# Cross-attention with a routed feed-forward: longer warm-up, V and value products earlier, clock fillers out of the score loop, two small splits

## The chip, the cores and the metric

The kernel runs on one Trainium2 chip, the same program on all 8 cores, each with its own batch element. The metric is device time in microseconds of the slowest core. Before the change it is 52.85 us, the median of three runs (52.70, 52.85, 53.12).

## The reference, cut to what matters

Each core holds x (256 tokens by 128) and a context (512 by 128). It computes a layer norm of x, cross-attention with 16 heads of 8 channels (the softmax is over the 256 queries, not over the keys), a residual sum, a second layer norm, and a feed-forward in which each token uses one of 8 experts.

```python
attn = einsum('bhnc,bhlc->bhnl', qh * scale, kh)
attn = softmax(attn, axis=2)                   # over the queries n
attn = attn / sum(attn, axis=-1)               # over the keys l
x = x + einsum('bhnl,bhlc->bhnc', attn, vh).reshape(...) @ Wo.T
top1 = argmax(x @ Wg.T)                        # one of 8 experts
h = gelu((xhat * s_e + b_e) @ w1 + bb1)        # of every expert, masked
x = x + mask * (h @ w2 + bb2)
```

## The kernel before, in words

**Units and banks.** A unit is one head and one block of 128 keys: its scores are a 128 x 256 tile (keys by queries). There are 64 units. Two units share a PSUM bank, so the score loop has 32 banks, 0 to 31, held in a ring of four (`RING`). The heads form four groups of four: banks 0 to 7 are group 0, 8 to 15 group 1, 16 to 23 group 2, 24 to 31 group 3. A group has two halves of four banks.

**One unit's way.** TensorE makes the scores (`scores`, line 715), VectorE the negated maxima of a bank (line 508), ScalarE the exponentials with their sums (line 606). After a half, VectorE takes the reciprocal sums (`reciprocal_sums`, line 449, two banks after the half's last) and GpSimd multiplies them into the values (`weigh`, line 351, writes `v_hat`). TensorE then multiplies `v_hat` with the exponentials (`values`, line 723): eight matmuls for each of the half's two jobs. The last half is weighed by VectorE in `PIECES` of 2, 2, 2, 1 and 1 units.

**What fixes the order.** Every engine executes its list in order. TensorE's list is written by hand: after `scores(m)` come the jobs that a table hangs on bank m: `PROJECT_Q1`, `PROJECT_V`, `PROJECT_Q`, `FIRST_LAYER`, `MERGE_WO` and `VALUES`. VectorE has a like table. `scores(m)` waits until bank m-4 has its exponentials. For group i it also waits for the group's keys and for one piece of `q_block`. A `values` job waits for `v_hat` of its half.

**GpSimd's list.** After the first group's work come: the parts of group 1's queries and their four `spread_heads(1)` (line 314); `split_q` (lines 324 and 326), which needs `q_all`; `weigh(0)`, `weigh(1)`; the product `w1_scaled`; the four `spread_heads(2)`, which wait for the moved queries; `weigh(2)`; the product `w1_bias`; `weigh(3)`; group 3 likewise.

**SP's list.** After the loads it moves rows from partition to partition: four DMAs of keys for group 1 (line 271), four for group 2, then four of queries for group 2 (line 265), which wait for `split_q`; then group 3 likewise.

**Fillers.** `keep_busy` issues bf16 matmuls of constants that nothing reads: 21 ahead of x (`WARMUPS`), 2 ahead of the key projection (`BUSY["keys"]`), 2 each ahead of banks 4, 5, 10, 12, 19 and 24 (`FILL`), and some in the tail.

**The tail.** After the last exponentials the output is turned, normalised and multiplied by Wo; the second norm and the routing follow; line 563 masks the hidden layer in two products of 256 columns; line 849 makes the outputs.

Of the kernel before, what the change touches and what calls it, by code (L numbers as in the profile page):

```python
# [7 lines left out]
ALU = mybir.AluOpType  # L8
# [4 lines left out]
P = 128  # L13
D = 128
N = 256
# [19 lines left out]
EB = E // HB  # L35
PIECES = (2, 2, 2, 1, 1)
SHARED = GROUPS * HALVES - 1
# [6 lines left out]

WARMUPS = 21
BUSY = {"keys": 2, "normalise": 3, "copy_o_t": 5, "rstd": 8}

FILL = {4: 2, 5: 2, 10: 2, 12: 2, 19: 2, 24: 2}
PROJECT_Q1 = 2
PROJECT_Q = 5  # L50
PROJECT_V = (6, 8)
COPY_V = 9
FIRST_LAYER = 19
COPY_W1 = 20
MERGE_WO = 23
COPY_MERGED = 24
VALUES = {(0, 0): (13, 14), (0, 1): (15, 16), (1, 0): (17, 18), (1, 1): (21, 22), (2, 0): (25, 26), (2, 1): (28, 28)}
COPY_O = 28
# [16 lines left out]
def cross_attention_moe(nc, x, query_in, key_in, value_in, ffn_in, b2_in, out):  # L75

    with ExitStack() as stack:  # L77
# [213 lines left out]
        def _(pool):  # L291
# [19 lines left out]

            def spread_heads(i):
                for j in range(TILES):
                    pool.tensor_scalar(q_block[:, i - 1, j, :], q_rows[:, i - 1, :].bitcast(F32), of_head[:, j:j + 1], 1.0,  # L314
                                       ALU.mult, ALU.mult).then_inc(s[f"q_block_ready_{i}"], 1)
# [49 lines left out]
            pool.wait_ge(s["q1_ready"], 1)  # L365
            spread_heads(1)
            split_q()
            pool.wait_ge(s["v_copied"], 1)
            pool.wait_ge(s["ones_filled"], 1)
            pool.wait_ge(s["v_hat_zeroed"], 2)  # L370
            weigh(0)
            weigh(1)
            pool.wait_ge(s["ffn_loaded"], 16)
# [18 lines left out]
        def _(dve):  # L392
# [168 lines left out]
            for a in range(HB):  # L561
                dve.wait_ge(s["gelu_done"], a + 1)
                dve.tensor_tensor(hid_m[:, a, :], hid[:, a, :], S[2][:, a * N:(a + 1) * N], ALU.mult).then_inc(  # L563
                    s["hid_masked"], 1)
            dve.wait_ge(s["y_projected"], NB)
# [63 lines left out]
        def _(pe):  # L629
# [22 lines left out]
            pe.matmul(S[1][:, 0:P], centre[:, :], wq_t[:, :], start=True, stop=True).then_inc(s["wq_centred"], 1)  # L652
            keep_busy(S[3], BUSY["keys"])
            pe.wait_ge(s["wk_rows_ready"], 1)
# [33 lines left out]
            def scores(m):  # L688
# [14 lines left out]
                if m == RING - 1:  # L703
                    pe.wait_ge(s["k_half_made"], 1)
                keep_busy(S[m % RING], FILL.get(m, 0))
                for b in range(PAIR):
# [32 lines left out]
            def first_layer():  # L739
                pe.wait_ge(s["w1_made"], 2)  # L740
                pe.wait_ge(s["q_made"], 1)
                pe.matmul(G[:, 0:E * H], centre[:, :], w1_scaled[:, :, :].rearrange("p e h -> p (e h)"),
                          start=True, stop=True)
                pe.matmul(G[:, E * H:E * H + E], centre[:, :], wg_t, start=True, stop=True)
                for a in range(HB):
                    ins = pe.matmul(G[:, E * H + E + a:E * H + E + a + 1],
                                    w1_bias[:, a * EB:(a + 1) * EB, :].rearrange("p e h -> p (e h)"), ones[:, :],
                                    start=True, stop=True)
# [21 lines left out]
            after(PROJECT_Q, project_q)  # L770
            after(FIRST_LAYER, first_layer)
            after(MERGE_WO, merge_wo)
            for (i, half), banks in VALUES.items():
# [72 lines left out]
            for a in range(HB):  # L846
                pe.wait_ge(s["hid_masked"], a + 1)
                for t in range(NB):
                    ins = pe.matmul(x2_bank(t)[:, 0:D], hid_m[:, a, t * P:(t + 1) * P], w2[:, a, :], start=False,  # L849
                                    stop=(a == HB - 1), skip_group_check=True)  # L850
                    if a == HB - 1:
                        ins.then_inc(s["y_projected"], 1)
# [51 lines left out]
```

## Time and profile before

| what | value |
|---|---|
| median of three runs | 52.85 us |
| profiled execution | 53.03 us |
| its span, slowest core (core 5) | 51.24 us (51.2 on the page) |
| spans of the eight cores | 48.3 to 51.2 us |
| PE busy | 43.5 us (85%) |
| ACT busy | 36.6 us (71%) |
| DVE busy | 33.8 us (66%) |
| POOL busy | 20.2 us (39%) |
| granted TensorE clock by core | 0.960 to 1.000 |

Times in the rows below are microseconds from the start of the core's span. PE is TensorE, DVE is VectorE, ACT is ScalarE, POOL is GpSimd, SPq is the queue of SyncE that issues DMAs. The end of a matmul is modelled, so the distance from one start to the next is the better measure of what it takes.

### The profile page before, as it was taken

How to read it: one execution, taken by the hardware profiler on the slowest of the kernel's cores; microseconds unless marked ns; L12 is line 12 of the kernel's file. 1: busy time of each engine (PE TensorE's matmuls, PEld its weight loads, DVE VectorE, ACT ScalarE, POOL GpSimd, SP SyncE). 2: the span in 40 equal slices, each digit the busy share in tenths (PEclk: the TensorE clock that was granted, in tenths of full speed). 3: DMA queues.
4: the chain of work that ended last, by engine and by line, in shares of the span. 5: the costliest groups of instructions: out<-in, count | busy, mean ns of one | idle time of the engine just before them, and what ended most of it. 6: DMA issues, size and time to landing. Idle time of an engine off the chain costs nothing.

```text
span 51.2 us, 1124 instructions; the slowest of 8 cores (48.3 to 51.2 us)
## 1 busy us (share of the span) xinstructions
PE 43.5 (85%) x339; PEld 29.6 (58%) x339; DVE 33.8 (66%) x95; ACT 36.6 (71%) x149; POOL 20.2 (39%) x50
## 2 busy tenths in 40 slices
PE   4959999996793947999999999999899989787910
PEld 4937897583574635345468375356565468556800
DVE  1017036669998999686764999997997444846020
ACT  0904250669999999999999799999999911636100
POOL 4853900699989965397101940300200000500000
PEclk9999999999999999999999999999999999999555
DMA  0593083002224422332220000000000000000011
GB/s 0 148 218 80 19 175 149 0 0 51 51 70 109 109 51 52 94 93 53 54 58 0 6 0 0 0 13 0 0 0 0 0 0 13 0 0 0 0 51 52
DMA packets 2134, 2.27 MB, mean 44 GB/s; under 512 B 456, under 2 KB 1616, under 8 KB 2128
## 3 DMA queue, kind: packets, MB, share of 16 engines
q1 hardware_dynamic: 1840, 2.06, 16.3%
q10 hardware_dynamic: 288, 0.13, 0.9%
q8 instruction: 3, 0.05, 0.4%
q14 instruction: 3, 0.02, 0.1%
HBM read 1.01 MB, written 0.13 MB: 22 GB/s over the span
## 4 chain that ended last, share of the span: by engine, by line
PE 48%; ACT 19%; issue 16%; DMA 6%; DVE 5%; POOLq 1%; POOL 1%; DVEq 0%
ACT expd L606 17%; PE o_acc L723 13%; PE scores L715 13%; DMA x_sb<-x 6%; PE scores L638 2%; PE mixed_too L849 2%; PE mixed_too L658 2%; PE scores L642 2%; PE general L638 2%; PE mixed L663 2%; PE general L849 2%; POOLq L77 1%; PE mixed L826 1%; PE scores L648 1%; DVE neg_max L508 1%
## 5 line engine op out<-in xcount | busy, mean ns | idle before, releaser
L606 ACT ACTIVATE expd<-scores,neg_max 128x256 f32<-128x256 f32 x63 | 27.3, 706 | 0.7 <-DVE neg_max L502 0.4
L606 ACT ACTIVATION_READ_ACCUMULATOR expd<-scores,neg_max 128x1 f32 x63 | 22.1, 412 | 0.0
L508 DVE TENSOR_REDUCE neg_max<-scores 128x2 f32<-128x512 f32 x31 | 20.3, 679 | 2.4 <-PE scores L715 2.2
L715 PE MATMUL scores<-q_block,k_rows 128*128 128x256 f32 x60 | 14.1, 324 | 1.5 <-DMA k_rows<-k_parts 0.8
L715 PEld LDWEIGHTS scores<-q_block,k_rows 128*128 128x128 f32 x60 | 8.9, 189 | 6.9 <-issue 6.5
L723 PE MATMUL o_acc<-expd,v_hat 128*32 128x256 f32 x128 | 10.1, 389 | 0.2 <-POOL v_hat L351 0.2
L633 PE MATMUL scores<-const-bfloat16-1.0 128*128 128x128 bf16 x48 | 5.6, 263 | 2.0 <-PEq L897 0.8
L314 POOL TENSOR_SCALAR q_block<-q_rows,key_pack 128x256 fp32r<-128x256 f32 x12 | 5.5, 478 | 3.8 <-DMA q_rows<-q_parts 3.7
L633 PEld LDWEIGHTS scores<-const-bfloat16-1.0 128*128 128x128 bf16 x48 | 4.2, 120 | 3.5 <-issue 3.1
L351 POOL TENSOR_TENSOR v_hat<-v_ones,recip_sum 128x72 f32<-128x72 f32 x7 | 2.1, 311 | 7.4 <-DVE recip_sum L449 7.0
L723 PEld LDWEIGHTS o_acc<-expd,v_hat 128*32 128x32 f32 x128 | 3.0, 108 | 2.8 <-POOL v_hat L351 0.4
L389 POOL TENSOR_TENSOR rstd<-var,minus_half 128x2 f32<-128x2 f32 x1 | 0.7, 704 | 7.5 <-DVE var L542 7.5
L333 POOL TENSOR_SCALAR q_block<-q_rows,key_pack 128x256 fp32r<-128x256 f32 x4 | 1.9, 478 | 3.1 <-DVE q_rows L422 3.1
L398 DVE BATCH_NORM_STATS2 stats<-x_sb 128x6 f32<-128x128 f32 x2 | 0.5, 285 | 2.7 <-DMA x_sb<-x 2.7
L572 ACT ACT_TABLE_LOAD x1 | 1.3, 1283 | 1.2 <-PEq L897 1.2
L579 ACT ACTIVATE x_t<-scores 128x256 f32<-128x256 f32 x1 | 0.4, 385 | 1.8 <-PE scores L648 1.8
L411 DVE SCALAR_TENSOR_TENSOR k_rows<-k_hi,key_pack,scores 128x256 fp32r<-128x256 f32 x1 | 0.5, 481 | 1.7 <-ACT k_hi L576 1.7
L615 ACT ACTIVATE hid_raw<-scores 128x256 f32<-128x256 f32 x2 | 0.8, 385 | 1.1 <-PE scores L820 1.1
L344 POOL TENSOR_TENSOR k_parts<-k_all,k_parts 128x256 fp32r<-128x256 f32 x2 | 1.4, 734 | 0.0
L624 ACT ACTIVATE y_sb<-mixed_too 128x128 f32<-128x128 f32 x1 | 0.3, 277 | 1.5 <-PE mixed_too L849 1.5
L849 PE MATMUL mixed_too<-ffn_pack,hid_m 128*128 128x128 f32 x4 | 1.1, 374 | 0.3 <-DVE hid_m L563 0.3
L576 ACT ACTIVATE k_hi<-general 128x256 fp32r<-128x256 f32 x1 | 0.4, 385 | 1.3 <-PE general L638 1.3
(151 smaller groups left out, 69.4 us busy)
## 6 DMA issues: line engine op xcount, KB each, us to landing
k_rows<-k_parts SPq DMA_DIRECT2D x12, 64.0 KB, 2.0
ffn_pack<-ffn_in SPq DMA_DIRECT2D x1, 401.0 KB, 3.1
q_rows<-q_parts SPq DMA_DIRECT2D x8, 32.0 KB, 1.9
key_pack<-key_in SPq DMA_DIRECT2D x1, 197.5 KB, 2.9
x_sb<-x SPq DMA_DIRECT2D x1, 128.0 KB, 2.9
key_pack<-key_in SPq DMA_DIRECT2D x1, 128.0 KB, 3.9
wq_t<-query_in ACTq DMA_DIRECT2D x1, 64.0 KB, 3.1
wv_t<-value_in SPq DMA_DIRECT2D x1, 64.0 KB, 3.7
```

Source lines behind the costliest of these rows:

```text
L314: pool.tensor_scalar(q_block[:, i - 1, j, :], q_rows[:, i - 1, :].bitcast(F32), of_head[:, j:j + 1], 1.0, ALU.mult, ALU.mult).then_inc(s[f ...
L333: pool.tensor_scalar(q0_block[:, j, :], q0_rows[:, :].bitcast(F32), of_head0[:, j:j + 1], 1.0, ALU.mult, ALU.mult).then_inc(s["q_block_rea ...
L344: pool.tensor_tensor(k_parts[:, 1, KEY_HALVES[n]], k_all[:, KEY_HALVES[n]], k_parts[:, 0, KEY_HALVES[n]].bitcast(F32), ALU.subtract).then_ ...
L351: pool.tensor_tensor(v_hat[:, half_units(i, half), slot(i)].rearrange("p (j b) c -> p j b c", b=PAIR), v_ones[:, half * PAIR:(half + 1) * ...
L508: dve.tensor_reduce(neg_max[:, m * PAIR:(m + 1) * PAIR], S[m % RING][:, :].rearrange("p (b n) -> p b n", b=PAIR), AX.X, ALU.max, negate=Tr ...
L572: act.activation(warm[:, :], zero[:, :], ACT.Exp)
L606: act.activation(expd[:, u, :], scores_of(u), ACT.Exp, bias=neg_max[:, u:u + 1], scale=1.0, accum_out=sum_of(u)).then_inc(s["exps_done"], 1)
L633: pe.matmul(bank[:, 0:P], busy, busy, start=True, stop=True)
L638: pe.matmul((S[2], G)[n][:, 0:L // 2], wk_rows[:, :], ctx_t[:, KEY_HALVES[n]], start=True, stop=True).then_inc(s["k0_projected"], 1)
L715: ins = pe.matmul(scores_of(m * PAIR + b), k, q, start=True, stop=True)
L723: return pe.matmul(O[j * ROWS:(j + 1) * ROWS, 0:N], v_hat[:, u, :], expd[:, u, :], start=(l == 0 and i in (0, PACKED)), stop=(l == LB - 1 ...
L849: ins = pe.matmul(x2_bank(t)[:, 0:D], hid_m[:, a, t * P:(t + 1) * P], w2[:, a, :], start=False, stop=(a == HB - 1), skip_group_check=True)
```

## The change

Nothing is computed in another way; the order and the fillers differ. The 21 warm-up fillers become 28, and the fillers ahead of the key projection and in the score loop go. The two halves of the V projection move from banks 6 and 8 to 3 and 5, and the copy of V from bank 9 to bank 6. The full query projection moves from bank 5 to bank 7; its product on VectorE comes one bank later. The value products start after bank 9 instead of 13, and those of group 1's first half come after banks 15 and 16 instead of 17 and 18. On GpSimd, `weigh(0)` goes between the second and third `spread_heads(1)`, and `split_q` after the fourth. The first layer's bias part becomes a job of its own. The first mask product is made in two halves of 128 columns, and the last half's pieces are 4, 2, 1 and 1.

```diff
-PIECES = (2, 2, 2, 1, 1)
+PIECES = (4, 2, 1, 1)
...
-WARMUPS = 21
-BUSY = {"keys": 2, "normalise": 3, "copy_o_t": 5, "rstd": 8}
-
-FILL = {4: 2, 5: 2, 10: 2, 12: 2, 19: 2, 24: 2}
+WARMUPS = 28
+BUSY = {"normalise": 3, "copy_o_t": 5, "rstd": 8}
+
 PROJECT_Q1 = 2
-PROJECT_Q = 5
-PROJECT_V = (6, 8)
-COPY_V = 9
-FIRST_LAYER = 19
-COPY_W1 = 20
+PROJECT_V = (3, 5)
+COPY_V = 6
+PROJECT_Q = 7
+FIRST_LAYER = 18
+FIRST_BIAS = 20
+COPY_W1 = 21
...
-VALUES = {(0, 0): (13, 14), (0, 1): (15, 16), (1, 0): (17, 18), (1, 1): (21, 22), (2, 0): (25, 26), (2, 1): (28, 28)}
+VALUES = {(0, 0): (9, 10), (0, 1): (12, 13), (1, 0): (15, 16), (1, 1): (19, 21), (2, 0): (24, 25), (2, 1): (28, 28)}
...
-            spread_heads(1)
-            split_q()
+            spread_heads(1, range(0, PAIR))
             pool.wait_ge(s["v_copied"], 1)
             pool.wait_ge(s["ones_filled"], 1)
             pool.wait_ge(s["v_hat_zeroed"], 2)
             weigh(0)
+            spread_heads(1, range(PAIR, TILES))
+            split_q()
             weigh(1)
...
-                dve.tensor_tensor(hid_m[:, a, :], hid[:, a, :], S[2][:, a * N:(a + 1) * N], ALU.mult).then_inc(
-                    s["hid_masked"], 1)
+                for cols in ((slice(0, P), slice(P, N)) if a == 0 else (slice(0, N),)):
+                    dve.tensor_tensor(hid_m[:, a, cols], hid[:, a, cols], S[2][:, a * N + cols.start:a * N + cols.stop],
+                                      ALU.mult).then_inc(s["hid_masked"], 1)
...
-            keep_busy(S[3], BUSY["keys"])
...
-                keep_busy(S[m % RING], FILL.get(m, 0))
...
             def first_layer():
-                pe.wait_ge(s["w1_made"], 2)
+                pe.wait_ge(s["w1_made"], 1)
...
+            def first_bias():
+                pe.wait_ge(s["w1_made"], 2)
...
             for a in range(HB):
-                pe.wait_ge(s["hid_masked"], a + 1)
                 for t in range(NB):
+                    pe.wait_ge(s["hid_masked"], (t if a == 0 else NB) + 1)
```

## Rows read from the trace of the kernel before

**Rows 1.** The list of cores: span and mean granted TensorE clock.

```profile
core 2: 49.6 us, clock 0.983
core 5: 51.2 us, clock 0.963
```

**Rows 2.** Timeline of core 5, ScalarE: start, duration, what, idle before.

```profile
11.12 0.48 ACT L606 ACTIVATE expd<-scores,neg_max 128x256 f32<-128x256 f32 x1 [0.39 <-DVE neg_max L502]
...
15.74 0.63 ACT L606 ACTIVATE expd<-scores,neg_max 128x256 f32<-128x256 f32 x1
...
16.15 0.65 ACT L606 ACTIVATE expd<-scores,neg_max 128x256 f32<-128x256 f32 x1
...
38.02 0.80 ACT L606 ACTIVATE expd<-scores,neg_max 128x256 f32<-128x256 f32 x1
...
38.47 0.80 ACT L606 ACTIVATE expd<-scores,neg_max 128x256 f32<-128x256 f32 x1
...
39.39 1.28 ACT L609 ACT_TABLE_LOAD   x1
```

**Rows 3.** The chain in order of time, core 5: start, length, what.

```profile
23.04 0.43 PE scores L715 x2
23.47 0.57 PE o_acc L723 x8
```

**Rows 4.** Timeline of core 5, TensorE: the fillers, x, the late keys, bank 8.

```profile
0.76 2.40 PE L633 MATMUL scores<-const-bfloat16-1.0 128*128 128x128 bf16 x21 [0.76 <-PEq L897]
3.69 0.69 PE L648 MATMUL scores<-ident_logits,x_sb 128*128 128x128 f32 x2 [0.53 <-DMA x_sb<-x]
...
5.05 1.22 PE L638 MATMUL scores<-key_pack,wk_rows 128*128 128x256 f32 x2
...
9.48 0.83 PE L642 MATMUL mixed<-key_pack 128*128 128x256 f32 x2
...
16.16 0.47 PE L715 MATMUL scores<-q_block,k_rows 128*128 128x256 f32 x2 [0.82 <-DMA k_rows<-k_parts]
```

**Rows 5.** Timelines of core 2: TensorE, then ScalarE, then VectorE.

```profile
3.27 0.69 PE L648 MATMUL scores<-ident_logits,x_sb 128*128 128x128 f32 x2
...
6.50 0.80 PE L663 MATMUL mixed<-x_t,wq_rows 128*128 128x256 f32 x2
...
15.37 0.47 PE L715 MATMUL scores<-q_block,k_rows 128*128 128x256 f32 x2 [1.55 <-ACT expd L606]
...
9.60 0.47 ACT L606 ACTIVATE expd<-scores,neg_max 128x256 f32<-128x256 f32 x1 [0.58 <-DVE neg_max L502]
...
38.35 1.28 ACT L609 ACT_TABLE_LOAD   x1
...
15.88 1.37 DVE L508 TENSOR_REDUCE neg_max<-scores 128x2 f32<-128x512 f32 x2 [0.95 <-PE scores L715]
```

**Rows 6.** Timelines of core 7: TensorE, then ScalarE.

```profile
3.17 0.69 PE L648 MATMUL scores<-ident_logits,x_sb 128*128 128x128 f32 x2
...
8.47 0.47 ACT L606 ACTIVATE expd<-scores,neg_max 128x256 f32<-128x256 f32 x1 [0.63 <-DVE neg_max L502]
```

**Rows 7.** Timelines of core 5: GpSimd, then the DMA queue of SyncE.

```profile
17.10 0.40 POOL L324 CAST q_parts<-q_all 128x256 fp32r<-128x256 f32 x1
...
21.32 1.84 POOL L314 TENSOR_SCALAR q_block<-q_rows,key_pack 128x256 fp32r<-128x256 f32 x4 [1.45 <-DMA q_rows<-q_parts]
23.12 0.31 POOL L351 TENSOR_TENSOR v_hat<-v_ones,recip_sum 128x72 f32<-128x72 f32 x1
...
17.52 2.36 SPq L265 DMA_DIRECT2D q_rows<-q_parts  x4
```

**Rows 8.** The same two places on core 4: DMA queue, then GpSimd.

```profile
16.24 3.33 SPq L265 DMA_DIRECT2D q_rows<-q_parts  x4
...
22.79 0.31 POOL L351 TENSOR_TENSOR v_hat<-v_ones,recip_sum 128x72 f32<-128x72 f32 x1
```

**Rows 9.** Busy time from 12 to 44 us of core 5: stretch, TensorE, granted clock, DMA.

```profile
12.00:44.00 32.00, 28.95 (x249) 1.00 0.14 35
```

More of the change, by code:

```diff
@@ L310, in _, with spread_heads @@
             pool.memset(v_hat[:, UNITS // 2:, :], 0.0).then_inc(s["v_hat_zeroed"], 1)
-            def spread_heads(i):
-                for j in range(TILES):
+            def spread_heads(i, heads=range(TILES)):
+                for j in heads:
                     pool.tensor_scalar(q_block[:, i - 1, j, :], q_rows[:, i - 1, :].bitcast(F32), of_head[:, j:j + 1], 1.0,
@@ L771, in _ @@
             after(FIRST_LAYER, first_layer)
+            after(FIRST_BIAS, first_bias)
             after(MERGE_WO, merge_wo)
```

## The prediction, made before the changed kernel was run

> **What bounds the kernel now.** I read the list of cores first, since the time is that of the slowest. Core 5 takes 51.24 us and core 2 takes 49.6 [rows 1]. The profiled execution took 53.03 us, 1.79 more than its span and 0.18 above the median of the runs, so I sum spans and add 1.8.
>
> The chain of waits in order of time shows who hands on to whom (one bank and one value job of it are in [rows 3]), the timelines of single engines show when. There are three stages.
>
> *Start.* On core 5 the first exponential comes at 11.12 [rows 2], on core 2 at 9.60 [rows 5], on core 7 at 8.47 [rows 6]. x differs by 0.5 us at most; the rest is TensorE's clock. A pair of 256-column matmuls lasts 1.22 us at 5.05 on core 5, at the 1.2 GHz level, and 0.47 at 16.16 [rows 4], at the 2.4 GHz level. The pairs that lie between mark the rise: 0.83 at 9.48 on core 5 [rows 4], 0.80 at 6.50 on core 2 [rows 5]. TensorE had stood still for 0.53 us ahead of x on core 5 [rows 4] and not measurably on core 2.
>
> *Score stage.* From 11.12 to the table load at 39.39 core 5 takes 28.27 us [rows 2]. An exponential takes 0.41 (15.74 to 16.15) and one of the last six 0.45 (38.02 to 38.47). Of the 27.36 us between the first start and the last, 57 x 0.41 + 6 x 0.45 = 26.1 are work; so ScalarE starves for some 1.3 us, mostly behind TensorE, which needs 0.43 for a bank's scores and 0.57 for a value job [rows 3], 1.00 against ScalarE's 0.82.
>
> *Tail.* From the table load to the end: 11.85 us on core 5 [rows 1, 2], 11.25 on core 2 [rows 1, 5]. Core 5's last output matmuls again ran at 1.2 GHz; that costs 0.6.
>
> **The start after.** 21 fillers take 2.40 with the last one's modelled end [rows 4], so one takes 0.105 (2.1 / 20, if that end is 0.3) to 0.114 (2.40 / 21); 28 from 0.76 end at 3.7 to 3.95, and I take 3.7. Where x comes as on core 5, that costs nothing; where it comes as on cores 2 and 7, the transposes wait 0.4 to 0.5 [rows 5, 6]. So a core that is warm early has its first exponential at 3.7 + 5.3 = 9.0 (core 7: 3.17 to 8.47 is 5.3 [rows 6]). The hole before x is closed, so I expect the rise no later than on core 2, about 6.9. That core starts at 9.60 + 0.15 = 9.75: it begins 0.43 later [rows 5], but less of its work falls into the slow part, and half of the shift is lost there. Gain on the slowest core: 11.12 - 9.75 = 1.4; bounds nothing and 2.1. The two key fillers end as `wk_rows` comes; dropping them gains nothing.
>
> **Score stage after.** Without fillers, with V early and value jobs from bank 9, TensorE is done with banks 8 to 15 and four value jobs 8 x 0.43 + 4 x 0.57 = 5.7 us after bank 8 starts. That part is a gain; the copy of V no longer stands behind bank 9's maxima.
>
> Then comes the job that I take to decide: the first value job of half (1, 0) now stands after bank 15, ahead of bank 16's scores. It needs `weigh(2)`, and on GpSimd `weigh(2)` still comes after all four `spread_heads(2)`, which wait for the moved queries. Those come later than before, since `q_all` is now made after bank 8's maxima, and bank 8 waits for its moved keys. Counting from bank 8's start:
> - its maxima start 0.51 later (15.37 to 15.88) and take 0.68 (half of 1.37) [rows 5]; the product `q_all` takes 0.41 (no row of its own: I take an exponential-sized 0.41, bounds 0.3 and 0.5); the cast 0.40 and 0.03 to the issue: 2.03
> - issue of the first query move to `v_hat`: 17.52 to 23.12 + 0.31 = 23.43, so 5.91 [rows 7]. On core 4 it is 16.24 to 23.10 = 6.86, a late landing [rows 8]; core 1 and core 2 are like it, five cores like core 5
> - TensorE takes it 0.04 later, 0.57 for the job, then bank 16; from a bank's start to its exponential 0.51 + 0.73 = 1.24
>
> Bank 16's first exponential comes 2.03 + 5.91 + 0.61 + 1.24 = 9.8 us after bank 8's start. ScalarE would want it at 1.24 + 16 x 0.41 = 7.8. So it starves for 2.0 us, and TensorE stands still for 7.94 - 5.7 = 2.2. Behind the waiting job are bank 16 and all later ones; for 16 there are no scores, so no maxima either.
>
> From there to the table load: 28 x 0.41 + 3 x 0.45 + 0.92 (38.47 to 39.39) = 13.75, and 0.55 of starving that stays (bank 17 comes behind a value job, bank 22 behind `COPY_W1`): 14.3. The whole from bank 8 to the table load is 24.1. Bank 8 starts 5.77 after the first exponential (9.60 to 15.37 [rows 5]; its keys' moves set it).
>
> The other edits: four slower exponentials instead of six, 2 x 0.04 = 0.08, counted above. `split_q` shifted also shifts group 3's moves, 0.6 us; their landing is covered, as ScalarE is 2 us late by then. The split first layer changes places by one bank. The mask in halves: 512 columns take VectorE 0.68 [rows 5], so 128 fewer may start the first output 0.17 earlier, and a fourth instruction costs about as much; the last output waits for all of them: nothing, bounds -0.17 and +0.1.
>
> **Sum.** Core with a late rise: 9.75 + 5.77 + 24.1 + 11.25 = 50.9. Early: 9.0 + 29.9 + 11.25 = 50.1. A late landing now lies on the path: +0.95 (three cores of eight); a tail at the low clock +0.6 (cores 5 and 7 of eight). The slowest of eight draws one of these on a rather late core: 51.5. Against 51.24 that is +0.3: **53.3 us**, 0.9% over the median. On one and the same core: -1.4 (start), -1.3 + 0.55 (starving), -0.1, +2.0 (the new wait) and some +0.5 for the slowest of eight landings.
>
> **Rivals.**
> 1. *The wait is not there, or is hidden.* It vanishes if `v_hat` of half (1, 0) is ready at bank 8 + 5.9 instead of 7.9, so that bank 16 is in time; each 0.1 us of that gives 0.1. Then the stage shrinks by 2.0, and the slowest core ends at 49.2: **51.0 us**. For it: five cores land evenly and `weigh(2)` is short. Against it: the 1.8 us of `spread_heads(2)` and 3.8 of moves are in [rows 7] as they are, and nothing in the change shortens them.
> 2. *The clock rises no earlier on the worst core.* First exponential at 11.12, bank 8 at 16.16 [rows 4], + 24.1 + 11.85 = 52.1: **53.9 us**. For it: a hole of about 0.4 us stays where the two key fillers were, and core 2 rose only at 6.9 without a hole ahead of x.
> 3. *The clock falls in the new hole.* TensorE then meets bank 16 at 1.2 GHz, where a bank and a value job take 2.0 instead of 1.0. At the start of core 5 the low clock held from 5.05 to about 9.9 [rows 4]; half of such a stretch is 1.2 to 2.4 us of work, some 1.5 after slack: **54.8 us**. Against it: from 12 to 44 us the granted clock is 1.00, the 2.4 GHz level [rows 9], although core 2 stood still for 1.55 us ahead of bank 8 [rows 5]; that hole was shorter than 2.2, and fillers stood near it. The Trainium skill (TensorE: Matmul & The Clock Gate, section A second HAM failure mode: psum-queue depth-cycling) says that frequent short pauses while a stream cycles through PSUM banks can make the clock swing between its levels. By that rule the fillers' removal alone would bring this rival; the trace before, with pauses at nearly every bank and 1.00 throughout, does not show it.
>
> **Chances.** Forecast 0.50 (52.6 to 54.0 by itself, from the bounds above), rival 1 0.20 (with what lies between it and the forecast), rival 2 0.15, rival 3 0.15. A measurement of this kernel can't tell less than about 1% from no change, here 52.32 to 53.38. Faster: 0.19 of rival 1 and 0.03 of the forecast, 0.22. Same: 0.24 of the forecast, 0.04 of the others, 0.28. Slower: 0.50. The range 51.6 to 54.9 leaves out about 0.14 below and 0.06 above.
>
> **What the profile after would show.** First exponentials within 9.0 to 9.8 on all cores (wrong if one is at 11). TensorE idle for about 2.2 us ahead of a value job, put down to `v_hat` of GpSimd, seven or eight banks after bank 8; ScalarE idle for about 2 us right after bank 15 and little before. Query moves issued 2.0 us after bank 8's start. Granted clock 1.00 through the score stage. If the value job after bank 15 finds its `v_hat` ready, the forecast falls, and the time is nearer 51.

## The result, and the profile after

The changed kernel takes 55.67 us, the median of ten runs (54.42 to 56.51), beside 53.12 of the kernel before in ten runs (52.69 to 53.46). The ratio is 1.0252 with the 95% interval [1.0143, 1.0362], but it counts only the two fastest runs of the new kernel, 54.42 and 54.49, since in the others cores with a lower clock took longer, which the change itself causes in good part, as will be seen. The ratio of the two medians is 1.048. The kernel is slower: its fastest run of ten takes longer than the slowest of the ten before. The profiled execution took 54.42 us, of which 52.5 are the span of the slowest core, core 1.

The list of cores of the changed kernel (span, mean granted TensorE clock):

```profile
...
core 1: 52.5 us, clock 0.965
...
core 4: 50.9 us, clock 0.954
...
```

The eight spans lay between 48.3 and 51.2 us and lie between 50.9 and 52.5 now. The start is better on the three cores that were late (their first exponentials came at 9.60, 10.46 and 11.12 and come at 8.94, 9.48 and 9.13), and up to 0.35 later on the other five. Something after it costs all of them. On the page, the slices of the span and the costliest groups (count | busy, mean ns | idle before, released by):

```profile
PE   4995798897639997005999999979989998978810
...
PEclk9999999999999999999557999999999999999998
...
L608 ACT ACTIVATE expd<-scores,neg_max 128x256 f32<-128x256 f32 x63 | 27.3, 574 | 4.3 <-DVE neg_max L509 3.7
...
L723 PE MATMUL o_acc<-expd,v_hat 128*32 128x256 f32 x128 | 10.5, 404 | 3.8 <-POOL v_hat L351 3.8
```

The same lines of the page of the kernel before:

```profile
PE   4959999996793947999999999999899989787910
...
PEclk9999999999999999999999999999999999999555
...
L606 ACT ACTIVATE expd<-scores,neg_max 128x256 f32<-128x256 f32 x63 | 27.3, 706 | 0.7 <-DVE neg_max L502 0.4
...
L723 PE MATMUL o_acc<-expd,v_hat 128*32 128x256 f32 x128 | 10.1, 389 | 0.2 <-POOL v_hat L351 0.2
```

TensorE has two slices of nothing now (they lie in its idle time from 20.7 to 24.3 us), and right behind them the granted clock is 5, 5, 7 tenths for three slices. Value jobs waited 3.8 us in all for `v_hat` of GpSimd, where they waited 0.2 before, and nearly all of it in one place. The idle time ahead of the exponentials is 4.3 us, where it was 0.7.

The chain in order of time on core 1, from bank 8's scores to the value job behind bank 15 (start, length, what):

```profile
15.24 0.49 PE scores L715 x2
...
15.75 0.69 DVE neg_max L509
16.44 0.34 DVE q_all L434
...
16.83 0.41 POOL q_parts L324
...
17.26 0.51 SPq L265
...
18.43 1.64 SPq L265
...
20.11 1.86 DMA q_rows<-q_parts
...
22.13 1.84 POOL q_block L314 x4
23.97 0.28 POOL v_hat L351
...
24.29 0.64 PE o_acc L723 x8
```

This is the forecast's chain, link by link. From bank 8's start to the first query move it takes 17.26 - 15.24 = 2.02 us (2.03 forecast). From there to the last landing it takes 4.71 (3.64 where the moves land evenly), since SP's third move is held for 1.64 where the others take 0.51 and 0.58; then come 1.84 for the four `spread_heads(2)`, and `weigh(2)`. TensorE's timeline of the same core (start, duration, what, idle before):

```profile
19.94 0.75 PE L715 MATMUL scores<-q_block,k_rows 128*128 128x256 f32 x4
24.29 0.64 PE L723 MATMUL o_acc<-expd,v_hat 128*32 128x256 f32 x8 [3.60 <-POOL v_hat L351]
24.86 0.74 PE L715 MATMUL scores<-q_block,k_rows 128*128 128x256 f32 x2
25.53 1.08 PE L723 MATMUL o_acc<-expd,v_hat 128*32 128x256 f32 x8
26.54 1.22 PE L715 MATMUL scores<-q_block,k_rows 128*128 128x256 f32 x4
```

The same core by stretches (length, busy time and instructions of PE, PEld, DVE, ACT and POOL, then PEclk, DMA share, GB/s):

```profile
20.70:24.30 3.60, 0.01 (x1) 0.01 (x2) 1.07 (x2) 2.78 (x14) 2.17 (x6) 1.00 0.37 91
24.30:28.40 4.10, 4.10 (x25) 2.49 (x26) 1.71 (x4) 1.26 (x5) 0.65 (x2) 0.58 0.12 32
28.40:44.00 15.60, 14.87 (x134) 8.99 (x132) 13.12 (x38) 14.37 (x63) 3.05 (x9) 1.00 0.01 2
```

TensorE stands still for 3.60 us; before, its longest idle time in the stage was the one ahead of bank 8, 1.55 in [rows 5]. The job behind it still runs at 2.4 GHz (0.57 to the next start); the one at 25.53 takes 1.01 to the next start, at the 1.2 GHz level, and the clock is back before 28.4. ScalarE had starved 3.2 us ahead of its 33rd exponential and starves 0.9 more ahead of its 35th. Starving means here and below the time from one exponential's start to the next, less the 0.41 that one takes; the idle time that the views give is up to 0.4 shorter (2.88 for the 3.2).

Cores 3, 4 and 5 lost the clock elsewhere, behind the hole ahead of bank 8 (a hole is a stretch in which TensorE stands still). Core 4, TensorE's timeline, then one stretch:

```profile
14.89 0.92 PE L715 MATMUL scores<-q_block,k_rows 128*128 128x256 f32 x4 [1.09 <-ACT expd L608]
15.74 1.08 PE L723 MATMUL o_acc<-expd,v_hat 128*32 128x256 f32 x8
16.75 0.80 PE L715 MATMUL scores<-q_block,k_rows 128*128 128x256 f32 x2
```

```profile
15.00:18.60 3.60, 3.60 (x23) 1.47 (x23) 2.42 (x5) 3.31 (x15) 3.16 (x8) 0.57 0.30 71
```

The view puts this hole down to an exponential, but what ends it is the fourth key move, issued on this core at 12.82 and landed 1.98 later, 0.09 ahead of the scores. All eight cores lost the clock once or twice: behind bank 8's hole on cores 2 to 6, behind the new hole on cores 0, 1, 2, 6 and 7. In the table, F is the first exponential's start and "stage" runs from there to the last one's start.

| cores | clock low near | F | stage | before, stage |
|---|---|---|---|---|
| 3, 4, 5 | 15 us | 9.09 to 9.16 | 29.4 to 29.6 | 27.4 to 28.1 on all cores |
| 0, 1, 7 | 24 us | 8.82 to 9.48 | 30.8 to 31.0 | |
| 2, 6 | both | 8.94 | 30.9, 30.7 | |

### The profile page after: what moved, and what is told of

It reads as the page before. It is cut to its first block, busy times and chain, and to the rows that moved or that the text cites. A ratio compares the mean times of both kernels' runs of the same rounds, so it can differ in the third digit from the quotient of the medians.

```text
span 52.5 us, 1109 instructions; the slowest of 8 cores (50.9 to 52.5 us)
## 1 busy us (share of the span) xinstructions
PE 41.5 (79%) x332; PEld 28.3 (54%) x332; DVE 33.5 (64%) x94; ACT 36.7 (70%) x149; POOL 20.1 (38%) x50
## 3 DMA queue, kind: packets, MB, share of 16 engines
HBM read 1.01 MB, written 0.13 MB: 22 GB/s over the span
## 4 chain that ended last, share of the span: by engine, by line
ACT 26%; issue 18%; PE 16%; DMA 11%; DVE 11%; SPq 6%; POOL 5%; POOLq 1%; DVEq 0%
ACT expd L608 23%; DMA key_pack<-key_in 8%; PE scores L715 5%; SPq L265 5%; PE o_acc L723 5%; DVE neg_max L509 4%; DMA q_rows<-q_parts 4%; POOL q_block L314 3%; PE mixed_too L853 2%; POOLq L77 1%; PE scores L640 1%; PE mixed L830 1%; POOL v_hat L351 1%; ACT hid L623 1%; DVE q_rows L423 1%
## 5 line engine op out<-in xcount | busy, mean ns | idle before, releaser
L608 ACT ACTIVATE expd<-scores,neg_max 128x256 f32<-128x256 f32 x63 | 27.3, 574 | 4.3 <-DVE neg_max L509 3.7
L608 ACT ACTIVATION_READ_ACCUMULATOR expd<-scores,neg_max 128x1 f32 x63 | 17.4, 278 | 0.0
L715 PEld LDWEIGHTS scores<-q_block,k_rows 128*128 128x128 f32 x60 | 9.4, 200 | 8.1 <-issue 7.8
L351 POOL TENSOR_TENSOR v_hat<-v_ones,recip_sum 128x72 f32<-128x72 f32 x7 | 2.2, 310 | 10.5 <-DVE recip_sum L450 10.5
L635 PE MATMUL scores<-const-bfloat16-1.0 128*128 128x128 bf16 x41 | 4.2, 281 | 0.8 <-PEq L901 0.8
L685 PE MATMUL o_acc<-wv_t,key_pack 128*128 128x128 f32 x8 | 1.3, 284 | 0.2 <-ACT expd L608 0.2
L640 PE MATMUL scores<-key_pack,wk_rows 128*128 128x256 f32 x2 | 0.7, 432 | 0.9 <-ACT wk_rows L583 0.9
```

The lines of the kernel that those rows point to most:

```text
L351: pool.tensor_tensor(v_hat[:, half_units(i, half), slot(i)].rearrange("p (j b) c -> p j b c", b=PAIR), v_ones[:, half * PAIR:(half + 1) * ...
L608: act.activation(expd[:, u, :], scores_of(u), ACT.Exp, bias=neg_max[:, u:u + 1], scale=1.0, accum_out=sum_of(u)).then_inc(s["exps_done"], 1)
L635: pe.matmul(bank[:, 0:P], busy, busy, start=True, stop=True)
L715: ins = pe.matmul(scores_of(m * PAIR + b), k, q, start=True, stop=True)
```

## The experiments

The theory was: the value job behind bank 15 makes all later banks wait for `weigh(2)`, and TensorE, standing still there and ahead of bank 8, loses its clock on top. The rivals: the fall comes from the missing fillers alone, or the start's new warm-up brings it. Versions marked "+ after" are edits of the changed kernel, "+ before" of the one before. Spans and stages are from the profiled executions.

### Value jobs where they were (+ after)

```diff
-VALUES = {(0, 0): (9, 10), (0, 1): (12, 13), (1, 0): (15, 16), ...
+VALUES = {(0, 0): (9, 10), (0, 1): (12, 13), (1, 0): (17, 18), ...
```

> The changed kernel with one edit undone: the value jobs of half (1, 0) go back from banks 15 and 16 to banks 17 and 18; no fillers are put back. If the waiting job is the cost (my theory), the idle time of ScalarE just before the 33rd exponential falls from the 1.5 to 3.2 us of the changed kernel to under 1 us, since bank 16 then waits only for the first piece of its queries; the clock no longer falls between 20 and 28 us, and the time is 52.3 to 53.2 us. If the missing fillers are the cost (rival), the clock still falls in the score stage on all cores, the job's place hardly matters, and the time stays at 54 to 55.7.

55.56 us (54.05 to 57.7, six runs), no gain. The wait did go: ScalarE starved 0 to 1.1 us ahead of the 33rd exponential. But the clock fell on every core, near 15 us on cores 1, 2, 5, 6 and 7 and near 24 on 0, 3 and 4, on the last two for twice as long as in the changed kernel; those two had the longest spans, 53.1 and 53.8. A hole stayed, though: TensorE still stood still for 0.7 to 2.0 us ahead of bank 16, and the three cores whose clock fell near 24 are the three with 1.75 or more. So taking the wait for `v_hat` away gains nothing while the clock falls, and the fall does not need the value job's place.

### Fillers in the two holes (+ after), run twice

```diff
+HOLES = {8: 20, 15: 36}
...
             for m in range(BANKS):
+                if m == 8:
+                    pe.wait_ge(s["exps_done"], PAIR * (m + 1 - RING))
+                    keep_busy(S[m % RING], HOLES[m])
                 scores(m)
+                if m == 15:
+                    pe.wait_ge(s["exps_done"], PAIR * (m + 2 - RING))
+                    keep_busy(S[(m + 1) % RING], HOLES[m])
```

> The changed kernel with all its orders, and fillers put into the two places where TensorE stands still: 20 ahead of bank 8's waits and 36 after bank 15's scores, ahead of the waiting value job. It separates the wait from the clock. My theory (wait and clock both cost): the granted clock stays at 1.00 from 6 to 44 us on every core, the idle time before the 33rd exponential stays near 2.0 us, those before the 21st, 23rd and 35th shrink to under 0.4, and the time is about 53.3 (52.9 to 53.8), the sum of the blind prediction without its clock rival. Rival (the clock is all of it): the time is 52.3 or less. Rival (the fillers only delay the matmuls behind them): 54.4 or more.

53.89 us (53.72 to 201.36, four runs) beside 52.63. In the profiled execution the cores 0 to 3 took four times as long (see the last section); the cores 4 to 7 had spans of 49.7 to 50.4 and the clock at 1.00 through the stage. So I ran the same kernel again.

> The changed kernel with fillers in both holes, once more, since only one die of the first look was undisturbed. There ScalarE was idle 1.9 to 2.3 us before the 33rd exponential and nowhere else for long, at a granted clock of 1.00. Theory: the same on all cores, spans 49.7 to 51, time 53.0 to 53.8, so the wait by itself costs about 0.5 to 1 us against the kernel before and the clock's falls the rest of the change's 2.5. Rival (the die was lucky): falls of the clock on several cores and 54 or more.

52.79 us (52.22 to 53.79, ten runs), ratio 0.9952 [0.9891, 1.0013], a little under the 53.0 to 53.8 that was expected. The ten fall into six of 52.2 to 52.8 and four of 53.6 to 53.8; the profiled one, 53.79, is of the four, and one of its cores had its first exponential only at 11.2. The granted clock is 1.00 through the stage on all eight cores. ScalarE starves 1.91 to 2.33 us ahead of the 33rd exponential and 0.17 ahead of the 35th. On core 3, TensorE, then GpSimd:

```profile
20.44 2.29 PE L636 MATMUL scores<-const-bfloat16-1.0 128*128 128x128 bf16 x36 [0.29 <-ACT expd L609]
22.70 0.64 PE L724 MATMUL o_acc<-expd,v_hat 128*32 128x256 f32 x8
...
20.53 1.84 POOL L315 TENSOR_SCALAR q_block<-q_rows,key_pack 128x256 fp32r<-128x256 f32 x4 [2.18 <-DMA q_rows<-q_parts]
22.34 0.31 POOL L352 TENSOR_TENSOR v_hat<-v_ones,recip_sum 128x72 f32<-128x72 f32 x1
```

The value job starts 0.05 after `weigh(2)` ends (22.34 + 0.31 = 22.65): it is `v_hat` that it waits for, not the fillers. The stage is 28.5 to 29.0. This is the changed kernel with the clock held and the wait left in, and its query moves landed evenly, in 3.64 to 4.04 us. So the 2.9 us between its median and the changed kernel's 55.67 are the clock and the late landing together, and what the wait costs is still in it. (The even landing goes with the fillers ahead of bank 8 as well; the last section says how.)

### The start alone (+ before)

```diff
-WARMUPS = 21
+WARMUPS = 28
...
-            keep_busy(S[3], BUSY["keys"])
```

> The kernel before with the start of the change alone: 28 fillers ahead of x and none ahead of the key projection. If the longer warm-up is what brings the clock up earlier, all cores have their first exponential between 8.8 and 9.7 us (before: 8.5 to 11.1), and the time is 52.2 us (51.8 to 52.6). If the earlier rise is chance or depends on something else of the change, a core at 10.5 us or later shows, and the time is 52.8 to 53.4. If early cores' delay ahead of x decides, it is 53.4 or more.

53.39 us (52.9 to 54.12, five runs), ratio 1.0185 [1.0051, 1.032]: slower, where a gain was expected. The first exponentials did come early, at 8.6 to 9.7 on all cores. But on seven cores the last query move landed 4.9 to 5.5 us after the first was issued, so that ScalarE starved 0.3 to 0.9 ahead of the 33rd exponential, and the clock fell on core 0 near 24 us and on core 7 near 15. The early start is real and is lost again behind it. As for the rival, the new start alone brought a fall on two cores, not on eight.

### One value job early (+ before)

```diff
-VALUES = {(0, 0): (13, 14), (0, 1): (15, 16), (1, 0): (17, 18), ...
+VALUES = {(0, 0): (13, 14), (0, 1): (15, 16), (1, 0): (15, 16), ...
```

> The kernel before with nothing but the value jobs of half (1, 0) moved from banks 17 and 18 to 15 and 16; its fillers stay. My theory: the job then waits for GpSimd's v_hat, bank 16 comes about 1 us later, ScalarE is idle for 0.9 to 1.2 us before the 33rd exponential, part of which is won back from the idle times that it has behind TensorE later; time 53.4 to 54.0. Should the clock fall in that shorter hole in spite of the fillers, up to 55. Rival (the place of the job is harmless): within 0.5% of before, 53.1.

53.37 us (53.0 to 55.23, five runs), ratio 1.019 [1.0007, 1.0373]. Core 0, TensorE, then ScalarE:

```profile
22.19 0.64 PE L723 MATMUL o_acc<-expd,v_hat 128*32 128x256 f32 x8 [1.04 <-POOL v_hat L351]
...
24.03 0.47 ACT L606 ACTIVATE expd<-scores,neg_max 128x256 f32<-128x256 f32 x1 [0.81 <-DVE neg_max L508]
```

That one edit makes the wait: TensorE idles 1.04 ahead of the job. I read the cores 0 to 3 alone, as the granted clock of the others was 0.81 in two stretches of 9 to 10 us each. There ScalarE starves 1.05 to 1.13 us ahead of its 33rd exponential, as expected (0.9 to 1.2), and some of the later starving vanishes in return: the stage is 28.2 to 28.5 beside 27.4 to 28.1. The wait alone is worth some 0.5 us of the stage on this kernel, not 2; it is also shorter here than in the changed kernel.

### `weigh(2)` first (+ after)

```diff
-            spread_moved(2)
             weigh(2)
+            spread_moved(2)
```

> The changed kernel with one move on GpSimd: weigh(2) goes ahead of the four spread_heads(2), so that v_hat of half (1, 0) is ready near 21 us and no value job waits; no fillers. Theory (the clock costs more than the wait): the idle time before the 33rd exponential falls under 1 us where the clock is up, yet the granted clock still falls to 0.50 for one stretch on every core, near 15 us or near 24 us, as in the run with the jobs at banks 17 and 18; the time is 53.3 to 55. Rival (the wait is the cause, also of the falls): clock 1.00 after 20 us everywhere, time 52.5 or less.

52.05 us (51.42 to 54.16, four runs) beside 52.96, ratio 0.9774 [0.9645, 0.9904]; 53.3 to 55 was expected. GpSimd on core 0:

```profile
19.46 0.31 POOL L351 TENSOR_TENSOR v_hat<-v_ones,recip_sum 128x72 f32<-128x72 f32 x1 [1.50 <-DVE recip_sum L450]
20.94 1.84 POOL L314 TENSOR_SCALAR q_block<-q_rows,key_pack 128x256 fp32r<-128x256 f32 x4 [1.17 <-DMA q_rows<-q_parts]
```

`v_hat` is ready before the queries land. ScalarE's starving ahead of the 33rd exponential falls to between 0 and 1.3 us, what is left being bank 16's own wait for its first `q_block`. The clock still fell near 15 us on cores 2, 4, 5 and 6 and near 23 on 1 and 7, and the spans sort by it: 48.1 and 49.0 without a fall, 49.1 to 49.6 with the early one, 50.7 and 50.8 with the late one. I had expected a fall on every core, and two had none; and I had overpriced the falls, of which only the late one shows fully in the end.

### `weigh(2)` first and fillers in the holes (+ after), run twice

```diff
+HOLES = {8: 20, 16: 10}
...
-            spread_moved(2)
             weigh(2)
+            spread_moved(2)
...
             for m in range(BANKS):
+                if m in HOLES:
+                    pe.wait_ge(s["exps_done"], PAIR * (m + 1 - RING))
+                    keep_busy(S[m % RING], HOLES[m])
                 scores(m)
```

> As the run before, with 20 fillers ahead of bank 8's waits and 10 ahead of bank 16's. Theory: neither wait nor fall is left. First exponentials 8.8 to 9.8 us, granted clock 1.00 from 7 to 44 us, from the first exponential to the last 27.0 to 27.8 us; the time is 51.0 to 52.0, less than both kernels. Rival (the early start or the late query moves spoil it anyway): 52.6 or more.

50.9 us (50.26 to 51.73, four runs) beside 52.96, ratio 0.9595 [0.9425, 0.9766]. Spans are 47.9 to 49.0, the clock is 1.00 from 7 to 44 us on all cores, and the stage is 26.7 to 26.95 (27.0 to 27.8 expected), with 26.1 of it the exponentials' own work by the prediction's count. The gain over the version above is not the clock's alone: the query moves land 3.64 to 4.01 us after the first issue here, 4.43 to 5.02 there.

> The run with weigh(2) first and both holes filled, once more, in more rounds and beside the others on one chip: 50.3 to 51.3, 3 to 5% under the kernel before. Rival (its first result was luck with late landings of the query moves): 52 or more.

51.07 us (50.43 to 52.17, six runs), ratio 0.9542 [0.9496, 0.9588].

### The hole ahead of bank 8 alone (+ after)

```diff
-HOLES = {8: 20, 16: 10}
+HOLES = {8: 20}
```

(The diff is against the version above.)

> Weigh(2) first and 20 fillers ahead of bank 8's waits only, none ahead of bank 16's. Theory: the falls near 15 us stay away; near 23 us the clock falls on two of eight cores, as it did with no fillers at all, so the time lies between 50.9 and 52.1, near 51.8. Rival (the fillers ahead of bank 8 are enough): 50.9, clock 1.00 from 7 to 44 us on every core.

50.58 us (50.43 to 51.64, four runs), ratio 0.9545 [0.9499, 0.9591]. On core 0, TensorE, and the granted clock of that core over the stage:

```profile
13.43 1.35 PE L636 MATMUL scores<-const-bfloat16-1.0 128*128 128x128 bf16 x20
14.67 0.83 PE L716 MATMUL scores<-q_block,k_rows 128*128 128x256 f32 x4
...
20.18 0.64 PE L724 MATMUL o_acc<-expd,v_hat 128*32 128x256 f32 x8
21.99 0.47 PE L716 MATMUL scores<-q_block,k_rows 128*128 128x256 f32 x2 [1.16 <-POOL q_block L315]
```

```profile
7.00:44.00 37.00, 33.40 (x300) 21.52 (x298) 30.16 (x81) 32.31 (x140) 16.16 (x36) 1.00 0.15 38
```

The clock holds on all eight cores. The hole ahead of bank 16 stays open for 1.16 us on core 0, where the query moves landed late; on the other seven they landed evenly and it is 0.46 us or less, where the version without any fillers had 1.64 and 1.69 us on the two cores that lost the clock near 23. So this version doesn't show that a long hole there does no harm; it shows that filling bank 8's leaves a short one. I had expected 51.8 with falls near 23; the rival, that closing bank 8's hole is enough, is right. The two versions can't be told apart (0.9595 and 0.9542 beside 0.9545), and both beat both kernels.

### The old fillers back (+ after)

```diff
+FILL = {4: 2, 5: 2, 10: 2, 12: 2, 19: 2, 24: 2}
-BUSY = {"normalise": 3, ...
+BUSY = {"keys": 2, "normalise": 3, ...
```

(With the two `keep_busy` calls that go with them.)

> The changed kernel with the fillers of the kernel before put back where they were: 2 ahead of the key projection and 2 each ahead of the scores of banks 4, 5, 10, 12, 19 and 24, that is behind their waits. Theory: the hole ahead of bank 16 is as long as before them, 2 us, so the clock still falls near 24 us on most cores; the falls near 15 us may go. Time 53.8 to 55. Rival (these 14 fillers are what held the clock): 1.00 through the stage on all cores and 53.3, as with the holes filled.

55.46 us (55.37 to 55.66, four runs) beside 52.96, more than the 53.8 to 55 expected. All fourteen fillers that the change took out are in again, and the clock still fell on all eight cores: near 15 us on 1, 3 and 4, near 24 on the others. On core 5 the low stretch was the longest, behind a value job that had waited 2.75 us for `v_hat`; the stretch from 24 to 31 us:

```profile
24.00:31.00 7.00, 7.00 (x42) 3.94 (x37) 2.74 (x5) 3.39 (x15) 2.46 (x6) 0.53 0.07 19
```

So the missing fillers are not the cause. Fillers inside the holes held the clock, and these beside them did not; whether twenty in one place beside a hole would have held it, no run shows. This version also gives the clock its price: its query moves landed in 3.66 to 4.20 us on seven cores, nearly as in the version with both holes filled, and it has the same wait for `v_hat`, yet it takes 55.46 us and that one 52.79 on the same chip. So most of these 2.7 us are the clock's.

### Four fillers ahead of the key projection (+ the best version)

```diff
+            keep_busy(S[3], 4)
             pe.wait_ge(s["wk_rows_ready"], 1)
```

> The run with weigh(2) first and both holes filled, and 4 more fillers ahead of the key projection, where TensorE stood still for 0.5 to 1.0 us. Theory (that hole decides how late the clock rises on the slowest core): the first exponentials come within 8.6 to 9.4 us on all cores (there: 8.6 to 9.8), and the time is 50.3 to 50.8. Rival (the rise does not depend on 4 fillers): a core at 9.7 or later again, 50.7 to 51.2. Rival (they delay the projection): 51.2 or more.

52.99 us (52.53 to 53.46, ten runs), ratio 1.0003 [0.9958, 1.0047], where 50.3 to 50.8 was expected: four fillers in a place where TensorE waits anyway cost the whole gain of 4%. The first exponentials were at 8.8 to 9.9 as before, but bank 8's keys landed at 15.8 to 17.7 instead of 14.3 to 15.4. On core 4 everything up to there is equal to 0.02 us in both versions, the issue of the fourth key move too (12.60 and 12.61). It lands 3.30 us later here and 1.98 in the best version. TensorE there:

```profile
13.45 1.35 PE L636 MATMUL scores<-const-bfloat16-1.0 128*128 128x128 bf16 x20
15.99 0.71 PE L717 MATMUL scores<-q_block,k_rows 128*128 128x256 f32 x4 [1.20 <-issue]
```

and the transfers of the same core from 13.5 to 15.0 us, by queue (packets, MB, share of 16 engines), then by issue (median us to landing):

```profile
q1 hardware_dynamic: 109, 0.13, 37.6%
q8 instruction: 1, 0.02, 3.9%
issues: line engine op xcount, KB each, median us to landing
k_rows<-k_parts SPq DMA_DIRECT2D x2, 64.0 KB, 2.8
```

One packet of instructions, 16 KB, starts at 13.89 and lasts 0.93 us. In the best version the stretch from 12 to 16 us, with all six of these moves, has none:

```profile
q1 hardware_dynamic: 224, 0.32, 34.3%
...
k_rows<-k_parts SPq DMA_DIRECT2D x6, 64.0 KB, 2.0
```

there the packet comes at 16.28, behind the moves that bank 8 waits for. It is so on all eight cores: with the four fillers the packet starts at 13.7 to 14.9 us and the fourth key move takes 3.3 to 4.1; without them it starts at 15.7 to 17.4, and on seven cores a later key move, which bank 8 does not wait for, takes the delay. Bank 8's fillers end before its keys land here, so a hole of 1.2 to 2.0 us is left behind them. On seven cores the clock held in spite of it; on core 0, with 1.87, it fell at 17.8 us.

### The kernel before with the cures (+ before)

```diff
-WARMUPS = 21
+WARMUPS = 28
+HOLES = {8: 20, 16: 10}
...
-            spread_moved(2)
             weigh(2)
+            spread_moved(2)
```

(The loop's two lines for `HOLES` as above; the table of jobs and the old fillers stay.)

> The kernel before with 28 fillers ahead of x, weigh(2) first on GpSimd and the same fillers ahead of the waits of banks 8 and 16, but with its own places for V, the query projection and the value jobs. It asks what the change's new order is worth once its two costs are gone. Theory (the order starves ScalarE less): here ScalarE stays idle 1.3 to 2 us in the stage, against 0.7 in the run with the new order, and the time is 51.8 to 52.8. Rival (the gain came from the start and the clock alone): 50.9, as with the new order.

53.43 us (53.14 to 53.64, ten runs), ratio 1.0123 [1.0082, 1.0164], slower than before, where 51.8 to 52.8 was expected. The clock is 1.00 from 7 to 44 us and the first exponentials are at 8.8 to 9.6. But bank 8's keys land at 15.6 to 17.1 here too; on core 0 from 13.3 to 15.0:

```profile
q8 instruction: 1, 0.02, 4.0%
...
k_rows<-k_parts SPq DMA_DIRECT2D x2, 64.0 KB, 2.8
```

ScalarE starves 1.3 to 2.1 us ahead of bank 8 and some 1.5 more in later places, where the old order still has its jobs; the best version has 0.3 and 0.2. So the longer stage (29.0 to 29.9 beside 26.7 to 27.0) has two causes of like size: 1.0 to 1.8 us are the late keys, and some 1.4 us the old order. The change's order is worth that much by this count; no run has the old order with these cures and keys in time.

## Why the prediction was right or wrong

The range 51.6 to 54.9 holds the profiled execution (54.42), not the median of the ten runs (55.67). The sign and the wait are the forecast's; two of its terms are not, and the rival that I gave 0.15 came on top of the forecast instead of in its place. It is rival 3's time that sets the top of the range; by the forecast's own, 52.6 to 54.0, no run of the changed kernel is in it.

**The start: right in its times, not in its reason.** Transposes begin at 3.70 or 3.71 on all cores, as taken. First exponentials are at 8.8 to 9.5; 9.0 to 9.8 was said. But I had put the late rise down to the hole ahead of x, and in the kernel before the cores 0 and 3 had that hole too (0.46 and 0.49 us) and rose at 4.8 and 4.5. What makes a core rise late is open. The rise "no later than 6.9" held in this execution (3.7 to 5.4), but not always: in the second run of the filled version one core rose at 9.7 and began at 11.2, and twice more in other versions of the changed kernel one core of eight did so. A late rise is not gone: rival 2 on one core.

**Bank 8 to the query moves: right.** Bank 8 starts 5.7 to 5.8 after the first exponential (5.77), the first move is issued 2.02 later (2.03).

**The new wait: right in place and price.** TensorE waited ahead of the value job behind bank 15 for `v_hat`, put down to GpSimd. With the clock held and moves landing in 3.64 to 4.04 us, ScalarE starved 1.91 to 2.33 us (2.0 forecast), and the stage was 28.5 to 29.0 (28.95 by the prediction's terms). In the changed kernel TensorE's hole was 3.4 to 3.7 us on the cores 0, 1 and 7, longer than the 2.2 said, mostly by the late landing; on the other five it was 2.0 to 2.3, but only because TensorE had lost its clock behind bank 8 and came to the hole later.

**The landing: a term that I put on three cores of eight lay on all eight.** From the first query move's issue to the last's landing it took 4.43 to 4.76 us on every core, where an even landing takes 3.64: 0.8 to 1.1 on the path of every core. The prediction drew this as chance, from [rows 8] against [rows 7]. It isn't chance. On the slowest core, 17.8 to 20.0 us:

```profile
q8 instruction: 1, 0.02, 3.4%
...
q_rows<-q_parts SPq DMA_DIRECT2D x2, 32.0 KB, 3.1
```

A 16 KB packet of instructions starts at 17.8 to 18.6 on all eight cores, just after the query moves are issued. In the kernel before it came at 17.1 us on core 2, 18.1 on core 4 and 20.1 on core 1, each time with query moves under way: the three late cores of the prediction, core 4's row among [rows 8]. On the other five it came at 19.5 to 21.7, in the key moves behind them, which nobody waited for. The transfers of before would have told this; I read only the landings.

**The clock: the step that failed.** "Granted clock 1.00 through the score stage" was wrong on every core. Rival 3 named this mechanism in the new hole, at a price of 1.5. On core 1 it can be checked: first exponential 9.48, the stage of the filled version 28.6, + 1.0 for the late landing = 29.6, measured 30.96, so 1.4. What no part of the prediction had is the fall ahead of that, behind bank 8. I had argued from core 2's 1.55 us hole there that the clock holds, and noted that fillers and V's products stood near it, but did not ask what happens when they go. The falls there cost little in this kernel (stage 29.4 to 29.6, no more than the late landing alone explains), since bank 16 waits anyway; where the wait is gone they cost 0.2 to 0.6 us (27.8 to 27.9 beside 27.3 to 27.6). And the old fillers put back did not prevent them.

**The sum.** For core 1 by the prediction's own terms for a rather late core, late landing included: 50.9 + 0.95 = 51.85. Measured 52.54: -0.3 (start), -0.4 (stage), +1.4 (clock), 0 (tail). The forecast's 51.5 had the clock at nothing and the landing at half. That explains the profiled execution. The median of all runs lies 1.25 above it, and no profile of such an execution of this kernel exists. In two other versions single cores had a low stretch about twice as long, spans of 53.1 to 53.8 and a mean clock of 0.936 or 0.937. Of the eight longer runs of the changed kernel, seven have a slowest core of 53.6 to 54.6 us at just that mean clock, where two single falls gave 0.934 and shorter spans. So it is likely that the median is made of such long low stretches, but no trace shows one in this kernel.

**Rival 1** (51.0 us if the wait is hidden) has the time that the order reaches once it is mended: with `weigh(2)` first and bank 8's hole filled the kernel took 50.6 to 51.1. For the kernel as it was changed rival 1 was wrong, as nothing in it hid the wait.

**Short pauses.** The Trainium skill (TensorE: Matmul & The Clock Gate, section A second HAM failure mode: psum-queue depth-cycling) says that short pauses in a stream that cycles through PSUM banks can make the clock swing. By that rule the fillers' removal should have been the cause. The runs say otherwise: with `weigh(2)` first, bank 8's hole filled and no filler beside it, the clock held on all cores, and with the old fillers back and the hole open it fell on all. The same page of the Trainium skill (section HAM oscillation — how this bites in real kernels) puts the loss to the engine's wait for data between bursts. The trace agrees in kind: behind [3.60 <-POOL v_hat L351] a job takes 1.01 instead of 0.57.

## What to carry to other kernels

Before moving a job forward in an engine's list, write down what it needs and what stands ahead of that on the producer's list: here one swap on GpSimd was worth some 1.8 us with the clock held (52.79 to 50.9 and 51.07), since a job behind bank 15 took all later banks with it. A filler belongs inside the hole, behind the wait that the next real instruction has for its bank and ahead of the one that makes the hole. Fourteen beside the holes did not hold the clock; twenty in one of them did on all eight cores, as long as the hole ended with them, and bank 8's scores started no later for it (14.67 on core 0 beside 14.69). And a few instructions more on one engine can make a far transfer late, so a change that looks free at its place should be timed, and the instruction packets looked up in the transfers of the profile.

## What the runs showed of the hardware that was not expected

**Instructions travel on the same DMA engines as the data.** Three 16 KB packets of queue 8 come on each core in each execution, 0.9 to 1.6 us each, and three of 8 KB of queue 14. A row move that is in flight when the first 16 KB packet comes lands 2.9 to 4.1 us after its issue instead of 1.8 to 2.0, and the two or three moves behind it land late too; this was so on all cores of the changed kernel and of the version with four more fillers, and on seven of the best one. The packet's place moves with the number of TensorE's instructions: it came at the value job behind bank 12 on core 1 of the changed kernel (18.48 us), and at the fillers ahead of bank 8 in the version with four more, and as early in the kernel before with the cures, which has six fillers more ahead of bank 8 than the best version and four matmuls of V fewer. The twenty fillers in bank 8's hole move it too: in the versions that have them it comes at 15.7 to 17.9 us, ahead of most query moves, and not at 17.8 to 18.6 among them. With the start alone it came at 18.6 to 19.8, and the fourth query move landed late on seven cores. But it isn't tied to one instruction: in the kernel before it came behind the 197th of TensorE's weight loads and matmuls on core 2 and behind the 275th on core 6. The Trainium skill (Runtime: NRT & Kernel Launch, section Instruction fetch mechanics) describes the instruction fetch in blocks of 16 KB and calls its cost mostly hidden. The size agrees with the packets here. The cost does not agree where a move on the critical path meets one: 0.8 to 1.1 us in the changed kernel, and the difference between 51.1 and 53.0 us for four fillers. That it is the packet, and not something that comes with it, rests on time and place in these traces; no run here moved the packet alone.

**The clock fell behind holes of 1.1 us and held behind holes of 1.5.** In the changed kernel it fell behind 1.1 us ahead of bank 8 on cores 2 to 6 and not on 0, 1 and 7 with the same hole; before, six cores kept it behind 1.54 to 1.56. Behind the hole of 2.0 to 2.3 us ahead of the value job behind bank 15 it fell on cores 2 and 6 and not on 3, 4 and 5. The length of one hole doesn't tell. On the five cores the clock had first risen at 4.8 to 5.4 us, on the three at 3.7 to 4.5. Why that should matter is open.

**One die four times slower.** In one execution of the filled version the cores 0 to 3 took 199.5 to 199.6 us and the others 49.7 to 50.4, TensorE of the slow ones busy 98% of it:

```profile
core 0: 199.6 us, clock 1.000
...
core 4: 50.4 us, clock 0.994
```

It did not come back in the ten later runs of the same kernel. No cause was found; the trace has no clock record for the four slow cores.
